# Row sums and edge counts in one stage, and the second edge sort as scatters

## The chip, the cores and the metric

The kernel runs on one core of a Trainium2 chip. The metric is the device time of one execution in microseconds (us). Before the change it is 6079.27 us, the median of three runs (6077.58 to 6081.87).

## The reference

The program is a chain of four graph layers, each with a mixture-of-experts layer behind it, on 3125 nodes of 256 features with 50,000 edges (`src`, `dst`, `edge_weight`). The change touches what is done with the edges:

```python
# layer 0: a weighted sum of rows (the kernel sums first and multiplies by W behind it)
h = jnp.einsum('nd,od->no', x, W)
msgs = edge_val[:, None] * h[edge_col]
out = jax.ops.segment_sum(msgs, edge_row, num_segments=N_NODES)
# layer 1: three GCN layers, layer 2: one; both over the unweighted graph with self-loops
norm = (dinv[src] * dinv[dst])[:, None]
agg = segment_sum(t[src] * norm, dst, num_segments=N)
# layer 3: attention over the edges, by dst
e = leaky_relu(s_src[src] + s_tgt[tgt], 0.2)
agg = segment_sum(proj[src] * attn[:, :, None], tgt, num_segments=n)
```

Layer 0's `x` is the layer norm of the input, its rows and columns are `src` and `dst`. So layer 0 needs the edges in order of their `src`, with weights; layers 1 and 2 only need to know how many edges run between two nodes; layer 3 needs the edges in order of their `dst`.

## The kernel before, in words

Nodes lie in 25 tiles of 128 (NT = 25, NP = 3200 with padding). The program is a sequence of stages, each with a block of instructions for every engine and a barrier at its end (L88). Inside a stage each engine runs its own instructions in the order in which they are written, and semaphores join them. The stages that matter here, in order:

- **First sort** (`sort_edges`, 75 to 470 us). Edges are brought into the order of their `src` tile: each edge gets a slot (lane, column) in a list of 128 lanes by 416 columns (ST), and GpSimd writes edges into that list in DRAM by 240 indirect scatters (L334). At the end the list is read back as `s_gi` (the row to fetch), `s_kl` (lane of the owner in its tile) and `s_wl` (weight); `s_own` names the tile of each column.
- **Row sums** (`aggregate`, L727 to L831). 26 turns over a ring of 16 columns, in two halves of 8 (RING, HALF). GpSimd gathers 128 rows of the table per column (L749). VectorE makes a weighted one-hot of the owners (L759), TensorE multiplies (L816, fp32, four PSUM buffers), VectorE adds the product to the tile of the sums `t_sb` (L788). The tiles' numbers are loaded into registers, 8 per half (L723). At a half's end VectorE copies the next 8 columns of indices (L790), which lets GpSimd go on.
- **Second sort** (`SecondSort`, L185 to L253), inside the same loop. For each of 400 columns of edges, VectorE makes a one-hot of the slot's lane scaled by the edge (L215), ScalarE one of its column (L227, L229), and TensorE multiplies the two into one PSUM tile (L236, fp32, 416 wide). At the end VectorE unpacks that tile into `d_gi` and `d_kl`, the list by `dst` that layer 3 uses.
- **Counting** (`tally_edges`, L854 to L1055). 122 groups of 4 columns of the first list (`Tally.ROWS`, `GROUPS`). VectorE loads four column numbers into registers (L973) and makes one-hots for each: `ty_ohr` 512 wide (L977) and `ty_ohl` 896 wide (L978). TensorE counts them into 7 PSUM banks (L1043, bf16, 28 matmuls per group), ScalarE casts the banks to uint16 (L1015), VectorE adds them to the running sum of the groups so far (`step`, L985), and SyncE stores that sum to `counts` in DRAM. Behind the loop a search lists the nodes with too many edges (`find_heavy`).
- **Dense layers** (`dense_layers`, L1059 on; three layers in one stage at 2113 to 2628 us, one at 3450 to 3639). SyncE loads two rows of `counts` per step, VectorE subtracts them (L1236), TensorE multiplies the difference with the node features in two halves (L1285, L1286). GpSimd only issues: the gathers for heavy nodes (L1115 to L1117, L1132), the store of their excess (L1120) and 25 stores of the table per layer (L1130).
- **Routing** (`route`, the one that ends at 2896 us) has a shared expert; GpSimd adds its bias there (L1480) and nothing else.

Of the kernel before, what the change touches and what calls it, by code (L numbers as in the profile page):

```python
# [17 lines left out]
P = 128  # L18
# [166 lines left out]
class SecondSort:  # L185


    HALVES = EC // HALF

    def __init__(self, ph, k, lists):  # L190
        self.k, self.lists = k, lists
        self.cleared, self.hot, self.away, self.stood, self.drawn, self.listed, self.chain, self.passed = (
            ph.sem("ss_" + n) for n in ("cleared", "hot", "away", "stood", "drawn", "listed", "chain", "passed"))
        self.zero = ph.sb("ss_zero", [EP, ST], BF16)
        self.lanes, self.tiles = ph.sb("ss_lanes", [EP, 2, HALF, P]), ph.sb("ss_tiles", [EP, 2, HALF, ST])
        self.row, self.none, self.lane = (ph.sb("ss_" + n, [P, ST]) for n in ("row", "none", "lane"))
        self.row_i, self.part = ph.sb("ss_row_i", [P, ST], I32), ph.sb("ss_part", [P, ST], I32)
        self.sums = ph.ps("ss_sums", [P, 512])

    def clear(self, v):  # L200

        v.memset(self.zero[:, :], 0.0).then_inc(self.cleared, 1)

    def begin(self, pe):

        pe.wait_ge(self.cleared, 1)
        pe.matmul(self.sums[:, 0:ST], self.zero[:, 0:P], self.zero[:, :], start=True, stop=False).then_inc(self.drawn, 2)

    def lane_hots(self, v, m, b):

        k = self.k
        v.wait_ge(self.drawn, m + 1)
        for j in range(HALF):
            col = m * HALF + j
            v.tensor_scalar(self.lanes[:, b, j, :], k.iota[0:EP, 0:P], k.edge_lane[:, ds(col, 1)], k.edge_value[:, ds(col, 1)],  # L215
                            ALU.is_equal, ALU.mult).then_inc(self.hot, 1)

    def tile_hots(self, a):

        k = self.k  # L220
        with a.Fori(0, self.HALVES // 2) as i:
            for b in range(2):
                m = 2 * i + b
                a.wait_ge(self.drawn, m + 1)
                a.sem_inc(self.passed, 1)
                for j in range(HALF):
                    a.activation(self.tiles[:, b, j, :], k.iota[0:EP, 0:ST], ACT.Abs, bias=k.edge_tile[:, ds(m * HALF + j, 1)]).then_inc(self.away, 1)  # L227
                a.wait_ge(self.away, m * HALF + HALF)
                a.activation(self.tiles[:, b, :, :], self.tiles[:, b, :, :], ACT.Relu, bias=k.ones[0:EP, 0:1], scale=-1.0).then_inc(self.stood, 1)  # L229

    def column(self, pe, m, b, j):

        if j == 0:
            pe.wait_ge(self.stood, m + 1)
        pe.wait_ge(self.hot, m * HALF + j + 1)
        mm = pe.matmul(self.sums[:, 0:ST], self.lanes[:, b, j, :], self.tiles[:, b, j, :], start=False, stop=False)  # L236
        if j == HALF - 1:
            mm.then_inc(self.drawn, 1)

    def end(self, pe):  # L240

        pe.matmul(self.sums[:, 0:ST], self.zero[:, 0:P], self.zero[:, :], start=False, stop=True).then_inc(self.listed, 1)

    def write(self, v):

        c = Chain(v, self.chain)
        gi, kl, _, _ = self.lists
        c(v.memset(gi[:, ST:SP_], 0))
        c(v.memset(kl[:, ST:SP_], -1.0))
        v.wait_ge(self.listed, 1)  # L250
        unpack(v, c, self.sums[:, 0:ST], self.row[:, :], self.none[:, :], self.lane[:, :], self.row_i[:, :], self.part[:, :])
        c(v.scalar_tensor_tensor(kl[:, 0:ST], self.none[:, :], -float(P), self.lane[:, :], ALU.mult, ALU.add))
        c(v.scalar_tensor_tensor(gi[:, 0:ST], self.none[:, :], float(DEAD + 1), self.row[:, :], ALU.mult, ALU.add))  # L253

def sort_edges(nc, k, x, keys, wt, ns, by_src, by_dst, rec, vrow_dram, table, eps=1e-5):


    with Phase(nc, "es") as ph:
# [37 lines left out]
        with nc.Block() as b:  # L296
# [40 lines left out]
            def _(v):  # L337
# [98 lines left out]
                for i in range(2, C):  # L436
# [25 lines left out]
                    elif i == PLACE0:  # L462
                        place(1, k.edge_lane[:, 0:EC], tile_f[:, :])
                        c(v.tensor_scalar(k.edge_tile[:, 0:EC], tile_f[:, :], -1.0, None, ALU.mult))
                        owners(1, by_dst)
                    elif i == PLACE0 + 1:
                        c(v.tensor_copy(slot[:, :], keys[0][:, :]))
                        c(v.scalar_tensor_tensor(slot[:, :], slot[:, :], float(P), lo[:, 1, :], ALU.mult, ALU.add))
                        c(v.tensor_scalar(k.edge_value[:, 0:EC], slot[:, :], 1.0, None, ALU.add))
                    elif i == PLACE0 + 2:  # L470
                        for m in (k.edge_lane, k.edge_tile, k.edge_value):
                            c(v.memset(m[:, EC:EC + HALF], 0.0))
# [252 lines left out]


def aggregate(nc, name, k, lists, table, acc, clear, second=None):  # L727

    gi, kl, wl, own = lists
    iters = ST // RING  # L730
    with Phase(nc, name) as ph:
        staged, landed, passed = ph.sem("staged"), ph.row_dmas(RING, 16 * iters), ph.sem("passed")
        oh_ready, summed, added = ph.sem("oh"), ph.sem("summed"), ph.sem("added")
        ix = ph.sb("ix", [P, RING], U32)
        rows, oh = ph.sb("rows", [P, RING, D]), ph.sb("oh", [P, RING, P])
        NB = 4
        pa = ph.ps("pa", [P, NB, 512])
        sort = SecondSort(ph, k, second) if second is not None else None
        split = SecondSort.HALVES // 2 if sort else 0
        with nc.Block() as b:  # L740
            @b.gpsimd
            def _(g):
                with g.Fori(0, iters) as i:
                    for j in range(RING):
                        if j % HALF == 0:

                            g.wait_ge(staged, 2 * i + j // HALF + 1)
                            g.sem_inc(passed, 1)
                        g.indirect_dma_start(rows[:, j, :], None, table,  # L749
                                             bass.IndirectOffsetOnAxis(ap=ix[:, j:j + 1], axis=0)).then_inc(landed[j].sem, 16)  # L750

            def one_hots(v, first, h):

                for j in range(h * HALF, (h + 1) * HALF):
                    col = first + j
                    if wl is None:
                        ins = v.tensor_scalar(oh[:, j, :], k.iota[:, 0:P], kl[:, ds(col, 1)], None, ALU.is_equal)
                    else:
                        ins = v.tensor_scalar(oh[:, j, :], k.iota[:, 0:P], kl[:, ds(col, 1)], wl[:, ds(col, 1)],  # L759
                                              ALU.is_equal, ALU.mult)  # L760
                    ins.then_inc(oh_ready, 1)

            @b.vector
            def _(v):
                number = [v.alloc_register(f"{name}_tile{j}") for j in range(HALF)]
                v.tensor_copy(ix[:, 0:HALF], gi[:, 0:HALF]).then_inc(staged, 1)
                v.tensor_copy(ix[:, HALF:RING], gi[:, HALF:RING]).then_inc(staged, 1)
                if clear:
                    v.memset(acc[:, :, :].rearrange("p k n -> p (k n)"), 0.0).then_inc(added, NB)
                else:  # L770
                    v.sem_inc(added, NB)
                one_hots(v, 0, 0)
                if sort:
                    sort.clear(v)
                    sort.lane_hots(v, 0, 0)

                def sweep(i, sorting):
                    for h in range(2):

                        tiles = load_tiles(v, number, own, i * RING + h * HALF)  # L780
                        one_hots(v, i * RING + (RING if h else 0), 1 - h)
                        if sorting:
                            sort.lane_hots(v, 2 * i + h + 1, 1 - h)
                        for j in range(h * HALF, (h + 1) * HALF):
                            tile = tiles[j % HALF]
                            v.wait_ge(summed, i * RING + j + 1)
                            v.wait_ge(added, i * RING + j + NB)
                            v.tensor_tensor(acc[:, :, ts(tile, P)], acc[:, :, ts(tile, P)],  # L788
                                            pa[:, j % NB, 0:D].rearrange("p (k n) -> p k n", k=KD), ALU.add).then_inc(added, 1)
                        v.tensor_copy(ix[:, h * HALF:(h + 1) * HALF], gi[:, ds(i * RING + RING + h * HALF, HALF)]).then_inc(staged, 1)  # L790

                if split:
                    with v.Fori(0, split) as i:
                        sweep(i, True)
# [2735 lines left out]
```

## Time and profile before

| | us |
|---|---|
| median of three runs | 6079.27 |
| the profiled execution | 6082.15 |
| its span | 6079.7 |
| row sums with second sort, then counting | 470 to 1726 |
| three dense layers | 2113 to 2628 |
| routing with the shared expert, from GpSimd's bias on | 2708 to 2896 |
| the fourth dense layer | to 3639 |

Over the span TensorE is busy 77%, VectorE 58%, ScalarE 42%, GpSimd 28%. Such a share is an average over some thirty stages, and an engine with a low share can still be the last one in a stage. A row of a timeline gives start, length, engine, line, operation and operands, and in brackets how long the engine had been idle before and what released it. A group of the lines view gives busy time and mean length over all its instructions, and then the idle time ahead of them.

### The profile page before, as it was taken

What the parts mean: (1) busy time and instruction counts of PE and PEld (TensorE: products, weight loads), DVE (VectorE), ACT (ScalarE), POOL (GpSimd) and SP (SyncE); (2) the same over time, 40 slices, a digit from 0 to 9 for tenths busy, and PEclk for the clock granted to TensorE, in tenths of its full rate; (3) what the DMA queues carried; (4) which work ended last, traced back from release to release, by engine and by line L of the source; (5) the groups of instructions that cost most, each with busy time, mean ns of one, the idle gap of its engine ahead of it and who ended that gap; (6) DMA issues with size and microseconds to landing.
All of it is one profiled execution on the core that took longest, in us unless ns stands there. A gap on an engine that the chain in (4) does not pass through costs nothing. (4 is left out here: it accounts for less than half of the span.)

```text
span 6079.7 us, 90698 instructions
## 1 busy us (share of the span) xinstructions
PE 4711.4 (77%) x22757; PEld 3384.5 (56%) x22758; DVE 3516.8 (58%) x7692; ACT 2539.5 (42%) x6026; POOL 1725.7 (28%) x1678
## 2 busy tenths in 40 slices
PE   5947997999969599989999394946656666565886
PEld 3525665444448499977888392733234444342486
DVE  9936777888765388752000566143689999746011
ACT  6956774666623200112233101313455566522343
POOL 4876775000001201010111300453344444200012
PEclk9988998999979799989999696967667777786998
DMA  1113333333326445520566430744244444500055
GB/s 32 20 7 91 101 101 83 151 151 151 151 99 195 140 119 152 142 74 1 182 199 188 133 107 23 226 156 133 57 114 137 133 136 133 147 24 31 0 187 167
DMA packets 413994, 694.54 MB, mean 114 GB/s; under 512 B 74082, under 2 KB 308908, under 8 KB 413324
## 3 DMA queue, kind: packets, MB, share of 16 engines
q1 hardware_dynamic: 332284, 493.64, 25.2%
q0 software_dynamic: 77040, 194.50, 11.7%
q10 hardware_dynamic: 4512, 4.46, 0.3%
q8 instruction: 79, 1.29, 0.1%
q14 instruction: 79, 0.65, 0.0%
HBM read 512.35 MB, written 179.77 MB: 114 GB/s over the span
## 5 line engine op out<-in xcount | busy, mean ns | idle before, releaser
L1832 POOL DMA_INDIRECT e_xb<-table,source x188 | 182.0, 968 | 2209.1 <-issue 1749.6
L1285 PE MATMUL a_pa<-a_diff,a_high 128*128 128x320 f32 (+1 forms) x2000 | 609.1, 319 | 179.4 <-DVE a_low L1193 174.1
L1043 PE MATMUL ty_pc<-ty_ohr,ty_ohl 128*128 128x512 bf16 (+1 forms) x3416 | 662.4, 357 | 2.0 <-DVE ty_ohl L978 2.0
L2719 POOL DMA_INDIRECT mx_at_rows<-heads,mx_at_ix x416 | 482.4, 1160 | 622.1 <-PE mx_at_pa L2765 516.8
L1810 DVE TENSOR_TENSOR e_ys<-e_py,e_bl 128x256 f32<-128x256 f32 x188 | 79.9, 425 | 968.9 <-PE e_py L1759 968.9
L1789 ACT ACTIVATE e_h<-e_phid,e_b 128x256 f32<-128x256 f32 (+1 forms) x760 | 333.1, 438 | 687.5 <-PE e_phid L1747 668.1
L1286 PE MATMUL a_pa<-a_diff,a_low 128*128 128x320 f32 (+1 forms) x2000 | 592.3, 311 | 0.0
L1015 ACT CAST ty_new<-ty_pc 128x512 uint16<-128x512 f32 x854 | 449.8, 542 | 267.2 <-PE ty_pc L1043 267.2
L1747 PE MATMUL e_phid<-e_xt,e_w 128*128 128x256 f32 (+1 forms) x2800 | 525.0, 345 | 2.9 <-ACT e_xt L1777 2.9
L1759 PE MATMUL e_py<-e_wl,e_h 128*128 128x256 f32 x2288 | 512.4, 379 | 0.0
L1043 PEld LDWEIGHTS ty_pc<-ty_ohr,ty_ohl 128*128 128x128 bf16 x3416 | 314.3, 98 | 350.1 <-DVE ty_ohl L978 3.6
L1747 PEld LDWEIGHTS e_phid<-e_xt,e_w 128*128 128x128 f32 x2800 | 463.5, 194 | 53.7 <-issue 4.6
L1285 PEld LDWEIGHTS a_pa<-a_diff,a_high 128*128 128x128 f32 (+1 forms) x2000 | 378.8, 189 | 188.9 <-DVE a_low L1193 176.6
L1236 DVE TENSOR_TENSOR a_diff<-a_cu 128x640 fp32r<-128x640 uint16 x480 | 392.5, 824 | 119.7 <-PE a_pa L1286 91.0
L2765 PE MATMUL mx_at_pa<-mx_at_rows,mx_at_oh 128*128 128x260 f32 x832 | 296.5, 478 | 208.3 <-DVE y_sb L2703 144.8
L1759 PEld LDWEIGHTS e_py<-e_wl,e_h 128*128 128x128 f32 x2288 | 424.9, 190 | 55.4 <-ACT e_h L1789 0.4
L749 POOL DMA_INDIRECT a_rows<-table,a_ix x416 | 405.5, 975 | 151.6 <-issue 122.9
L2786 ACT ACTIVATE mx_at_rows<-mx_at_rows 128x64 f32<-128x64 f32 x1664 | 406.9, 333 | 0.0
L1286 PEld LDWEIGHTS a_pa<-a_diff,a_low 128*128 128x128 f32 (+1 forms) x2000 | 379.2, 190 | 1.8
L816 PEld LDWEIGHTS a_pa<-a_oh,a_rows 128*128 128x128 f32 x1664 | 249.1, 193 | 200.1 <-issue 184.5
L236 PE MATMUL a_ss_sums<-a_ss_tiles,a_ss_lanes 125*128 125x416 f32 x800 | 348.0, 516 | 6.4 <-ACT a_ss_tiles L229 6.4
L334 POOL DMA_INDIRECT rec<-es_recs,es_tgt x240 | 312.0, 1300 | 131.3 <-issue 131.0
(643 smaller groups left out, 8484.3 us busy)
## 6 DMA issues: line engine op xcount, KB each, us to landing
counts<-ty_snap SPq DMA_DIRECT2D x123, 800.0 KB, 3.3
a_cu<-counts SPq DMA_DIRECT2D x500, 160.0 KB, 2.3
mx_work<-bc SPq DMA_DIRECT2D x160, 320.0 KB, 3.5
e_w<-in_L_ffn_W SPq DMA_DIRECT2D x33, 1024.0 KB
e_wl<-in_L_ffn_W SPq DMA_DIRECT2D x32, 1024.0 KB, 8.0
e_wl<-in_L_ffn_Wd SPq DMA_DIRECT2D x32, 1024.0 KB, 5.4
ybuf<-e_ys POOLq DMA_DIRECT2D x78, 256.0 KB, 5.7
e_w<-in_L_ffn_w SPq DMA_DIRECT2D x16, 1024.0 KB
```

Of the source, the lines that this page charges most:

```text
L236: mm = pe.matmul(self.sums[:, 0:ST], self.lanes[:, b, j, :], self.tiles[:, b, j, :], start=False, stop=False)
L749: g.indirect_dma_start(rows[:, j, :], None, table, bass.IndirectOffsetOnAxis(ap=ix[:, j:j + 1], axis=0)).then_inc(landed[j].sem, 16)
L1015: a.copy(new[:, u % 2, q * WIDE:q * WIDE + w], pc[:, q, 0:w]).then_inc(taken, 1)
L1043: mm = pe.matmul(pc[:, q, 0:w], ohl[:, h, j, ts(q, P)], ohr[:, h, j, 0:w], start=j == 0, stop=j == ROWS - 1)
L1236: ins = v.tensor_tensor(diff[rows, m % DIFFS, :], cu[rows, s % R, :], cu[rows, (s - 1) % R, :], ALU.subtract)
L1285: pe.matmul(pa[:, q, 0:H], high[rows, s, ts(q // 2, P)], moving, start=s == 0, stop=False)
L1286: mm = pe.matmul(pa[:, q, 0:H], low[rows, s, ts(q // 2, P)], moving, start=False, stop=s == NT - 1)
L1747: mm = pe.matmul(phid[:, (offs[l] + f) % NB, 0:size], ws[l][:, sl, q, f * P:(f + 1) * P], src, start=q == 0, stop=q == kt - 1)
L1759: mm = pe.matmul(py[:, (s * NR + n) % 2, 0:D], hs[-1][:, q, n * P:(n + 1) * P], wls[:, s, q, :], start=q == 0, stop=q == KL - 1)
L1789: a.activation(hs[l][:, f, :], phid[:, (offs[l] + f) % NB, 0:size], hidden[l][2], bias=bs[l][:, sl, f:f + 1]).then_inc(hact, 1)
L2719: g.indirect_dma_start(self.rows[:, h * STEP + j, :], None, self.table, bass.IndirectOffsetOnAxis(ap=self.ix[:, h, j:j + 1], axis=0)).then ...
L2786: ins = a.activation(part, part, ACT.Identity, scale=self.rows[:, j, D + q:D + q + 1])
```

## The change

1. `aggregate` and `tally_edges` become one stage, `sum_and_count` (phase "at"). One loop of 26 turns works on two halves of 8 columns each; with each half come 3 groups of 3 columns of the counting (156 groups for 122 of 4). A half is four pairs of columns. For each pair VectorE issues two or three pairs of counting one-hots, two weighted one-hots, one running sum in three pairs of the four, and two additions; TensorE issues five or six counting steps (three matmuls each) and then the two columns' products. The counting takes 7 of the 8 PSUM banks, so the row sums keep one bank, in two halves, in place of four banks. Column numbers are loaded three at a time, tile numbers two at a time.
2. The second sort leaves TensorE, VectorE and ScalarE. `sort_edges` now writes the slot and the edge of each entry (`edge_to`, `edge_rec`), and `SecondList` moves them by 400 indirect scatters on GpSimd into a DRAM list: 240 in the three-layer dense stage (80 per layer), 85 in the routing stage, 75 in the fourth layer's dense stage, where the list is also read back. At most 16 are outstanding.

VectorE in the loop of row sums before (`a_` is that phase, `a_pa` the product, `t_sb` the sums):

```order
L790 COPY a_ix<-s_gi 128x8
L723 TENSOR_LOAD s_own
L724 ISA
L759 TENSOR_SCALAR a_oh<-iota,s_kl,s_wl 128x128 x8
L788 ISA
L788 TENSOR_TENSOR t_sb<-t_sb,a_pa 128x2x128
L788 ISA
L788 TENSOR_TENSOR t_sb<-t_sb,a_pa 128x2x128
L788 ISA
L788 TENSOR_TENSOR t_sb<-t_sb,a_pa 128x2x128
```

VectorE in the merged loop, the second pair of a half (`at_snap` is the running sum, `at_pc` the PSUM banks, `y_sb` holds the cast counts):

```order
L844 TENSOR_SCALAR at_ohr<-at_near,at_right 128x512
L845 REGISTER_ALU
L845 TENSOR_SCALAR at_ohl<-at_near,at_left 128x896
L850 TENSOR_SCALAR at_oh<-iota,s_kl,s_wl 128x128 x2
L869 TENSOR_TENSOR at_snap<-at_snap,y_sb 128x3200
L706 TENSOR_LOAD s_own
L707 ISA
L858 ISA
L858 TENSOR_TENSOR t_sb<-t_sb,at_pc 128x2x128
L858 ISA
L858 TENSOR_TENSOR t_sb<-t_sb,at_pc 128x2x128
```

Eight one-hots and eight additions in a row have become pairs, and the counting's instructions and two kinds of register loads stand between them.

GpSimd in the three-layer dense stage before:

```order
L1115 DMA y_sb<-table,heavy 80x256
L1117 DMA a_ends<-counts,heavy 80x3200 x2
L1118 IOTA a_column_i 80x640
L1120 DMA excess<-a_ends 16x3200
L1130 DMA table<-y_sb 128x256 x25
L1132 DMA y_sb<-table,heavy 80x256
L1130 DMA table<-y_sb 128x256 x25
L1132 DMA y_sb<-table,heavy 80x256
```

And now (`rec_dst` is the new list in DRAM):

```order
L1048 IOTA a_column_i 80x640
L206 MEMSET d_gi 128x16
L207 MEMSET d_kl 128x16
L208 MEMSET a_sl_empty 128x416
L209 MEMSET a_sl_empty 128x416
L211 DMA rec_dst<-a_sl_empty 128x832
L222 DMA rec_dst<-edge_rec,edge_to 53248x2 x80
L1052 DMA excess<-a_ends 16x3200
L1063 DMA table<-y_sb 128x256 x25
L1065 DMA y_sb<-table,heavy 80x256
L222 DMA rec_dst<-edge_rec,edge_to 53248x2 x80
```

Each batch of 80 scatters stands behind a gather or an IOTA and ahead of the next layer's stores; the third batch, behind the last gather, is the last thing on the queue.

The diff, cut to its core:

```diff
+class SecondList:
+    def scatter(self, g, columns):
+        k = self.k
+        for n in range(self.sent, self.sent + columns):
+            h, c = n // HALF % 2, self.columns[n]
+            if n % HALF == 0 and n >= RING:
+                self.placed[h].wait(g, 16 * HALF * (n // RING))
+                g.sem_inc(self.onward, 1)
+            g.indirect_dma_start(self.rec, bass.IndirectOffsetOnAxis(ap=k.edge_to[:, c:c + 1], axis=0), k.edge_rec[:, c, :], None).then_inc(self.placed[h].sem, 16)
+        self.sent += columns
...
 class Tally:
-    ROWS = 4
-    GROUPS = (N_EDGES + NT * P * ROWS) // (P * ROWS)
+    ROWS = 3
+    GROUPS = 2 * (ST // RING) * ROWS
-    RING = 4
+    RING = 3
...
+def sum_and_count(nc, k, lists, table, acc, counts):
+    PAIRS = tuple((j, j + 1) for j in range(0, HALF, 2))
+    TURN = ROWS * BANKS
+    STEPS_BEFORE = tuple(TURN * (c + 1) // len(PAIRS) for c in range(len(PAIRS)))
+    AHEAD = ((1, (0, 1, 2)),), ((2, (0, 1)),), ((2, (2,)), (3, (0,))), ((3, (1, 2)),)
+    LAG = 2
...
+                def half(i, h, start=0, end=False):
+                    n = (2 * i + h) * ROWS
+                    columns = {}
+                    for c, pair in enumerate(PAIRS):
+                        for ahead, which_rows in AHEAD[c]:
+                            if not (end and ahead == ROWS):
+                                u = ahead % ROWS
+                                if u not in columns:
+                                    columns[u] = group_columns(n + ahead, u)
+                                hots(n + ahead, u, columns[u], which_rows)
+                        if c + 1 < len(PAIRS):
+                            one_hots(i, h, PAIRS[c + 1])
+                        elif not end:
+                            one_hots(i + h, 1 - h, PAIRS[0])
+                        if c in (1, 2) and start != 1:
+                            step(2 * i + h - 1, c, again=not start)
+                        elif c == 3:
+                            step(2 * i + h, 0, again=start != 1)
+                        add(i, h, pair)
+                    v.tensor_copy(ix[:, h * HALF:(h + 1) * HALF], gi[:, ds(i * RING + RING + h * HALF, HALF)]).then_inc(staged, 1)
...
+                with pe.Fori(0, iters) as i:
+                    for h in range(2):
+                        step = 0
+                        for c, pair in enumerate(PAIRS):
+                            while step < STEPS_BEFORE[c]:
+                                s, q = divmod(step, BANKS)
+                                count((2 * i + h) * ROWS + s, s, q)
+                                step += 1
+                            add_up(i, h, pair)
...
 def dense_layers
                     g.iota(column_i[:, :], pattern=[[1, W]], base=0, channel_multiplier=0).then_inc(chain, 1)
+                    second.fill(g, ph)
+                    second.scatter(g, columns[0])
                     g.wait_ge(chain, 2 + 6 * NG)
...
                     g.indirect_dma_start(k.y[0:SHOWN, NT - 1, :], None, table, bass.IndirectOffsetOnAxis(ap=k.heavy[:, 0:1], axis=0)).then_inc(met.sem, 16)
+                    second.scatter(g, columns[l])
+                second.finish(g)
+                if not first:
+                    second.collect(g, ph)
...
                     sh.bias(g)
+                    second.begin(ph, columns)
+                    second.scatter(g, columns)
+                    second.finish(g)
...
-        aggregate(nc, "a0", k, by_src, table, k.t, True, by_dst)
-        tally_edges(nc, k, by_src, counts)
+        sum_and_count(nc, k, by_src, table, k.t, counts)
+        second = SecondList(nc, k, by_dst, dram("rec_dst", (P * ST, 2), I32))
```

## Rows read from the trace of the kernel before

**Rows 1.** Stretches: us; busy us (count) of PE, PEld, DVE, ACT, POOL; clock; DMA.

```profile
480.00:1010.00 530.00, 476.22 (x2420) 330.45 (x2420) 384.55 (x1267) 371.72 (x450) 391.52 (x409) 0.99 0.34 101
1050.00:1710.00 660.00, 660.00 (x3414) 313.88 (x3412) 522.52 (x1093) 449.23 (x853) 0.00 (x0) 1.00 0.36 149
2725.00:2896.00 171.00, 164.20 (x724) 131.53 (x722) 38.76 (x81) 35.34 (x67) 0.00 (x0) 0.98 0.00 1
3466.00:3639.00 173.00, 170.24 (x1100) 167.04 (x1100) 126.81 (x204) 8.56 (x25) 0.00 (x0) 0.99 0.42 116
```

**Rows 2.** Groups by line, row sums: count, busy us, mean ns, idle.

```profile
L749 POOL DMA_INDIRECT a_rows<-table,a_ix x416 | 405.5, 975 | 151.6 <-issue 122.9 <-DVE a_ix L790 17.7 <-DVE a_ix L767 11.0
L236 PE MATMUL a_ss_sums<-a_ss_tiles,a_ss_lanes 125*128 125x416 f32 x800 | 348.0, 516 | 6.4 <-ACT a_ss_tiles L229 6.4
```

**Rows 3.** Groups by line, counting stage: matmuls, wide casts.

```profile
L1043 PE MATMUL ty_pc<-ty_ohr,ty_ohl 128*128 128x512 bf16 (+1 forms) x3416 | 662.4, 357 | 2.0 <-DVE ty_ohl L978 2.0
...
L1015 ACT CAST ty_new<-ty_pc 128x512 uint16<-128x512 f32 x732 | 429.3, 587 | 267.2 <-PE ty_pc L1043 267.2
```

**Rows 4.** VectorE timeline, one counting group: first one-hot, running sum.

```profile
1299.32 0.35 DVE L977 TENSOR_SCALAR ty_ohr<-ty_near,ty_right 128x512 bf16<-128x512 f16 x1 [1.07 <-PE ty_pc L1043]
...
1301.83 1.82 DVE L985 TENSOR_TENSOR ty_snap<-ty_snap,ty_new 128x3200 uint16<-128x3200 uint16 x1
```

**Rows 5.** Timeline: first and last instructions of the two stages.

```profile
469.83 0.17 DVE L766 COPY a_ix<-s_gi 128x8 uint32<-128x8 uint32 x1 [1.29 <-PEq L88]
471.35 5.39 DVE L769 MEMSET t_sb<- 128x6400 f32 x1 [1.27 <-issue]
...
1031.69 1.39 DVE L904 MEMSET ty_snap<- 128x1600 uint32 x1 [1.37 <-PEq L88]
1046.58 0.35 DVE L977 TENSOR_SCALAR ty_ohr<-ty_near,ty_right 128x512 bf16<-128x512 f16 x1 [0.80 <-DVE final L939]
...
1703.41 0.15 DVE L945 COPY ty_lanes<-ty_pm 128x1 f32<-128x1 f32 x1
...
1725.67 0.40 SPq L1866 DMA_DIRECT2D t_w<-in_L_gnn_WT  x1
```

**Rows 6.** Timeline, row sums: one-hots, an addition, matmuls of four columns.

```profile
476.66 1.95 DVE L759 TENSOR_SCALAR a_oh<-iota,s_kl,s_wl 128x128 f32<-128x128 f32 x8
...
703.88 0.42 DVE L788 TENSOR_TENSOR t_sb<-t_sb,a_pa 128x256 f32 x1 [0.21 <-DVE t_sb L788]
706.95 2.14 DVE L759 TENSOR_SCALAR a_oh<-iota,s_kl,s_wl 128x128 f32<-128x128 f32 x8 [0.58 <-issue]
...
1006.41 1.95 PE L816 MATMUL a_pa<-a_oh,a_rows 128*128 128x128 f32 x16
```

**Rows 7.** The register load of tile numbers: ns min/median/max.

```profile
L723 DVEq TENSOR_LOAD <-s_own x52: 594/597/857, 479.7 to 1013.6; - x52
```

**Rows 8.** One fp32 one-hot line, first sort: ns min/median/max.

```profile
L404 DVE TENSOR_SCALAR t_sb<-iota,es_lane,es_val_s x160: 327/336/776, 75.5 to 385.3; 125x128 f32<-125x128 f32 x160
```

**Rows 9.** GpSimd timeline, first sort: two scatters beside VectorE, the last.

```profile
138.78 2.75 POOL L334 DMA_INDIRECT rec<-es_recs,es_tgt  x1 [0.30 <-issue]
...
145.09 2.01 POOL L334 DMA_INDIRECT rec<-es_recs,es_tgt  x1 [0.30 <-issue]
...
458.74 1.19 POOL L334 DMA_INDIRECT rec<-es_recs,es_tgt  x1 [0.30 <-issue]
```

**Rows 10.** Timeline of the three dense layers and their end.

```profile
2298.21 0.55 POOL L1120 DMA_DIRECT2D excess<-a_ends  x1 [180.18 <-DVE a_ends L1214]
2327.49 1.40 POOL L1132 DMA_INDIRECT y_sb<-table,heavy  x1 [2.24 <-DMA table<-y_sb]
2495.43 0.95 POOL L1132 DMA_INDIRECT y_sb<-table,heavy  x1 [1.76 <-DMA table<-y_sb]
2541.84 0.83 DVE L1236 TENSOR_TENSOR a_diff<-a_cu 128x640 fp32r<-128x640 uint16 x1 [0.35 <-PE a_pa L1286]
2626.77 1.41 ACT L1171 COPY t_sb<-a_pa 128x320 f32<-128x320 f32 x4 [28.00 <-PE a_pa L1286]
```

More of the change, by code:

```diff
@@ L182, in unpack @@
     c(v.tensor_copy(row, part))
[L185 to L209, printed above, removed]
-        k = self.k
[L212 to L246, printed above, removed]
-        gi, kl, _, _ = self.lists
[L248 to L253, printed above, removed]
@@ L995, in _ @@
[L995 to L1002 removed]
+                v.memset(acc[:, :, :].rearrange("p k n -> p (k n)"), 0.0).then_inc(added, LAG)
+                numbers = [[v.alloc_register(f"at_column{s}_{j}") for j in range(ROWS)] for s in range(ROWS)]
@@ new lines, in _, with group_columns, hots @@
+                tile_numbers = [v.alloc_register(f"at_tile{j}") for j in range(2)]
+                def group_columns(n, u):
+                    v.load(numbers[u], column[0:1, ds(n * ROWS, ROWS)])
+                    return [v.snap(r, min_val=0, max_val=SP_ - 1) for r in numbers[u]]
+                def hots(n, u, columns, which_rows):
+                    v.wait_ge(counted, BANKS * n + BANKS)
+                    for j in which_rows:
+                        v.tensor_scalar(ohr[:, u, j, :], near[:, 0:WIDE], right[:, ds(columns[j], 1)], None, ALU.is_equal).then_inc(hot, 1)
+                        v.tensor_scalar(ohl[:, u, j, :], near[:, :], left[:, ds(columns[j], 1)], None, ALU.is_equal).then_inc(hot, 1)
@@ new lines, in _ @@
+                hots(0, 0, group_columns(0, 0), range(ROWS))
+                one_hots(0, 0, PAIRS[0])
+                half(0, 0, start=1)
+                half(0, 1, start=2)
+                with v.Fori(0, iters - 2) as i:
+                    half(i + 1, 0)
+                    half(i + 1, 1)
+                half(iters - 1, 0)
+                half(iters - 1, 1, end=True)
+                for u in (1, 2):
+                    step(2 * iters - 1, u)
+                c(v.tensor_scalar(order[:, :], order[:, :], lanes[:, 0:1], None, ALU.add))
@@ new lines, in add_up @@
+                def add_up(i, h, pair):
+                    for j in pair:
+                        col, slot = i * RING + h * HALF + j, h * HALF + j
+                        landed[slot].wait(pe, 16 * i + 16)
+                        pe.wait_ge(oh_ready, col + 1)
+                        pe.wait_ge(added, i * RING + h * HALF + pair[0] + LAG)
+                        for q in range(KD):
+                            mm = pe.matmul(sums[j % 2][:, q * P:(q + 1) * P], rows[:, slot, q * P:(q + 1) * P], oh[:, slot, :], start=True, stop=True)
+                        mm.then_inc(summed, 1)
@@ L1056, in _, with dense_layers @@
                 mm.then_inc(ranked, 1)
-def dense_layers(nc, name, k, counts, excess, table, layers, first=True):
+def dense_layers(nc, name, k, counts, excess, table, layers, second, columns, first=True):
     W, R, DIFFS, EARLY, LATE, BEHIND = NP // NG, 5, 4, 3, 8, 10
@@ L1083, in dense_layers @@
             whole, own, near_by = ph.sb("whole", [SHOWN, W]), ph.sb("own", [SHOWN, W]), ph.sb("near_by", [SHOWN, W], F32R)
+        second.begin(ph, sum(columns))
         wsb, bb = ph.sb("w", [P, len(turned), KD, D]), ph.sb("bb", [P, len(turned), D])
```

368 lines of the change are left out of this document (146 added, 222 removed).

## The prediction

> **What bounds the kernel now.** I read the page's shares first. VectorE is busy 58% of the span and GpSimd 28%, so neither bounds the whole; what the change is worth has to be read in the stages that it touches. The table by stretches comes next [rows 1]. In the edge stage with the row sums (480 to 1010 us) TensorE is busy 476 of 530 us; in the counting stage (1050 to 1710) it is busy all 660 us, while VectorE has 523 and GpSimd nothing to do. The granted clock is 0.99 to 1.00 in both, so this is TensorE at its 2.4 GHz level. Both stages are TensorE-bound, and each has engines with room that the other would use. The groups by line say what fills TensorE: 348 us of fp32 matmuls 416 wide, which are the second sort and nothing else [rows 2], and 662.4 us of counting matmuls [rows 3]. The VectorE timeline of the counting stage confirms it: four pairs of one-hots, one running sum, then 1.07 us idle until TensorE has ended a group [rows 4].
>
> The two stages run from 469.83 to 1725.67 [rows 5], 1255.8 us. Everything below is against that piece of the profiled execution (6082.2 us in all, 2.9 above the median of the three runs).
>
> **The merged stage: which engine is left as the bound.** It turns 52 times over half a ring: 8 columns of row sums and 3 groups of 3 rows of counting.
>
> TensorE per half: 9 counting rows at 662.4/488 = 1.357 us [rows 3] is 12.2; 8 columns at 1.95/4 = 0.49 [rows 6] is 3.9; in all 16.1 us. The second sort's 348 us are gone.
>
> VectorE per half: 9 pairs of one-hots at (1301.83 - 1299.32)/4 = 0.63 [rows 4], 5.65; 3 running sums at 1.82 less some overlap, 5.4 [rows 4]; 8 weighted one-hots at 2.14/8 = 0.27, 2.1; 8 additions, which now go in twos: 0.63 from the first to the second (0.42 and the 0.21 that it waits for the one before), then 0.34, so 4 x 0.97 = 3.9 [rows 6]; the copy of indices 0.2. Together 17.3 us, already more than TensorE. So VectorE becomes the bound, and TensorE, whose five or six counting steps stand ahead of each pair of columns, is hidden behind it.
>
> Two costs come on top, and I bound both.
> - Register loads: 7 per half at 0.60 [rows 7]. They add nothing where a long instruction is running ahead of them (the running sum stands ahead of three of the four tile loads). Directly behind an addition the next instruction came 0.58 us late [rows 6]; that holds for the loads of columns at the first two pairs, and in part for the two that stand behind a short one-hot. I take 1.5 us; the ends are 0 and 4.2 (7 x 0.60).
> - GpSimd's gathers beside VectorE: 8 per half. The trace never shows a gather beside these bf16 one-hots. A train of eight fp32 one-hots took 2.14 us beside gathers and 1.95 in the train that ran nearly alone [rows 6], some 0.1 us per gather. In the sort stage a 0.34-us one-hot took up to 0.78 beside a scatter, 0.43 late [rows 8]. So 8 gathers cost 0 to 3.5 us, with 0.85 the value nearest to the row of the same instruction.
>
> T = 17.3 + 1.5 + 0.85 = 19.6 us per half. The stage: what stands ahead of the first one-hots of the counting now (1046.58 - 1031.69 + 1.37 = 16.3 us [rows 5]), the clearing of the sums 5.4 [rows 5] and the first group's one-hots 1.9 make 23.5; 52 x 19.6 = 1019; the tail, from the first step of the search for heavy nodes to the next stage 1725.67 - 1703.41 = 22.3 [rows 5], of which some 3 us were the last store's landing and now lie beside that search, 19. In all 1062 against 1255.8: **-194 us**.
>
> ScalarE casts 3 x 7 banks at no more than 0.587, 12.3 us per half [rows 3], and loses what it did for the second sort, which is all of its 372 us in the first stretch [rows 1]; GpSimd has 8 x (0.95 + 0.30) = 10 us [rows 2], up to some 15 if it is held by three running sums. Both fit under 19.6.
>
> **The second sort as 400 scatters.** One takes 1.19 + 0.30 us undisturbed, up to 2.01 + 0.30 beside VectorE's scans and one-hots, and 2.75 + 0.30 once [rows 9]. Where they are put:
> - 85 in the routing stage: once GpSimd has added its bias, it has 171 us with nothing to do, and VectorE is busy only 39 of them [rows 1]; 85 x 1.49 = 127: hidden.
> - 75 in the fourth layer's dense stage, of 173 us [rows 1]: 135 at 1.8 each and some 8 for reading the list back and two copies: hidden, by 30 us.
> - 240 in the three-layer dense stage, 80 in each layer. The first 80 lie in GpSimd's 180 us wait for the excess [rows 10]. The second 80 lie ahead of the third layer's 25 table stores in GpSimd's queue and go by unseen up to about 1.85 us each. The last 80 begin behind the gather that ends at 2496.4 and the stage ended at 2628 [rows 10], so they have 131 us and room for 1.62 each. VectorE subtracts counts there 0.83 of every 1.18 us [rows 10], an instruction with two inputs, like those beside which scatters took 2 us, but with 0.35-us gaps. I take 1.8: 144 us and a last landing, **+15 us**. The ends: 0 at 1.49, and at 2.31 what the rival of the scatters below gives.
>
> In the first sort's stage VectorE loses seven short instructions and gains four; that stage ends on GpSimd's own scatters, the last at 458.74 [rows 9], so this is nothing.
>
> Sum: 6082 - 194 + 15 = 5903 for the profiled execution, **5900 us** against the median.
>
> **A rule that speaks against it.** What the rows show is in the bound on contention: 0.1 us per gather for the fp32 one-hots, 0.43 at most [rows 6, 8]. The Trainium skill (SBUF — State Buffer, "Who interferes with whom") says that a tensor_scalar in a two-port mode and a GpSimd operation hold a shared port pair for the whole instruction, and that the loser fully blocks. By that rule each gather could hold VectorE for all of its length. As a mechanism of this kernel: 8 x 0.95 = 7.6 us per half in place of 0.85, T = 26.4, stage 1415, +159 + 15, so about 6253. The rows bear out the waiting but a fraction of its length, so I give it 3 in 100.
>
> **Rivals.**
> - *Full overlap.* The loads hide and the gathers cost nothing: T = 17.3 to 17.8, the stage 942 to 968, the last scatters at 1.6 each: 5766 to 5792. For it: TensorE needs only 16.1, so nothing else holds the loop. Against: the 0.58 us behind the additions is plainly there in the loop of before [rows 6].
> - *Scatters outlast the dense layers.* At 2.31 each the second 80, which begin behind the gather that ends at 2328.9 [rows 10], end at about 2514, and the third layer's stores and its gather of heavy rows queue behind them (25 stores of some 0.55 us, gather near 2530), then 185 us more: the stage ends near 2718, +91, and the fourth layer's +9. Time about 5986. For it: the rows of 2.01 and 2.75 [rows 9]. Against: the gaps of 0.35 us after each subtraction.
> - *GpSimd becomes the bound and the kernel is slower.* Place: the gathers of the merged stage, held by VectorE's running sums and one-hots. The kernel is slower once the stage passes 1255.8 - 15, that is T = (1240.8 - 42.5)/52 = 23.0, 2.88 us per gather and its issue. At the row of 2.75 + 0.30 [rows 9] it is 24.4 per half, the stage 1311, the kernel near 6150. For it: the gathers of half a ring can be asked for only when an index copy at the end of a half releases them. Against: only 3 of the some 30 VectorE instructions of a half are as long as that one's neighbour, and beside one-hots and additions a gather took 0.975 on average [rows 2].
>
> **How the numbers follow.** Forecast (VectorE bounds, T 18 to 22, scatters up to +40): 0.59, its own range 5815 to 6025. Scatters outlast: 0.17. Full overlap: 0.12. GpSimd bound: 0.06. Ports fully blocked: 0.03. Something that just eats the gain (T near 23): 0.03. A measurement of this kernel can tell about 0.2%, 12 us. Faster than that 0.88, the same 0.04, slower 0.08. The range from 5790 (full overlap with the loads half covered) to 6025 (T = 22) leaves the slower cases and the best end of full overlap outside.
>
> **What would show it.** Right: in the merged stage VectorE is busy or loading registers nearly all the time, and TensorE shows gaps that end on one-hots or on additions; a half takes 18 to 22 us; the last scatters of the three-layer stage end after its last matmul by 0 to 40 us; routing and the fourth layer keep their lengths. Wrong: additions that wait for TensorE or for a gather in most pairs; gathers over 2 us; one-hots much longer than 0.35 and 0.45; the granted clock under 0.9 in the merged stage, whose matmuls now stand in gaps; a dense stage longer by more than 40 us.

## The result

| | median, us | runs | against before |
|---|---|---|---|
| before | 6078.4 | 8 | |
| after | 6028.5 (6021.8 to 6031.4) | 8 | 0.9915, 95% interval 0.9904 to 0.9926 |

The kernel is faster by 50 us, not by the 179 that were forecast, and the time lies 3.5 us outside the range. The profiled execution of after has a span of 6020.0 us, 59.6 less than that of before (the profiled one of before was 4 us above its median, that of after 7 below). Distances between the stages' barriers say where:

| stage | before | after | change | forecast |
|---|---|---|---|---|
| row sums and counting | 1255.9 | 1193.1 | -62.8 | -194 |
| three dense layers | 515.8 | 523.9 | +8.1 | +15 |
| routing with the shared expert | 198.0 | 201.1 | +3.1 | 0 |
| fourth dense layer | 189.8 | 191.3 | +1.5 | 0 |
| all others | | | -9.5 | 0 |

The others differ by under 3 us each; between two of the profiles below such an untouched stage differs by up to 6 us. So the miss is in the merged stage, 131 us of it.

The table by stretches for some 50 halves of the merged loop of after (columns as in [rows 1]):

```profile
510.00:1640.00 1130.00, 913.26 (x4814) 512.05 (x4813) 828.28 (x1926) 491.82 (x1064) 443.47 (x400) 0.95 0.44 157
```

TensorE, busy all the time in the counting stage of before [rows 1], is busy 81% here and its granted clock is 0.95. VectorE, which was to be the bound, is busy 73%: 302 us in which it did nothing. From one index copy to the next a half takes 22.4 us, where 19.6 were forecast. The timeline of VectorE in one half shows the holes, the instructions between them left out:

```profile
1023.64 0.17 DVE L890 COPY at_ix<-s_gi 128x8 uint32 x1
1026.29 0.35 DVE L844 TENSOR_SCALAR at_ohr<-at_near,at_right 128x512 bf16<-128x512 f16 x1 [2.48 <-PE at_pc L958]
...
1029.37 0.42 DVE L858 TENSOR_TENSOR t_sb<-t_sb,at_pc 128x256 f32 x1 [0.22 <-DVE t_sb L858]
1030.75 0.35 DVE L844 TENSOR_SCALAR at_ohr<-at_near,at_right 128x512 bf16<-128x512 f16 x1 [0.96 <-PE at_pc L958]
...
1035.53 0.45 DVE L845 TENSOR_SCALAR at_ohl<-at_near,at_left 128x896 bf16<-128x896 f16 x1
1037.97 0.35 DVE L844 TENSOR_SCALAR at_ohr<-at_near,at_right 128x512 bf16<-128x512 f16 x1 [1.99 <-issue]
```

There are three holes per half, here 2.48, 0.96 and 1.99 us, together 5.4, each in front of the first one-hot of a counting group. The view of waits adds them up over the same stretch, 259.7 us in all or 5.2 per half (who waited for whom: us in total, times, the longest):

```profile
DVE at_ohr L844 <- PE at_pc L958: 164.1, 104, 2.5
...
DVE at_ohr L844 <- issue: 95.6, 49, 2.0
```

That names TensorE for two holes of three. But the group for which these one-hots wait had been ended by TensorE 10 to 13 us before the hole began, so the cause is another one. What stands at just these three places is the register load of a group's three column numbers (L838). Its row, durations in ns as minimum, median and maximum:

```profile
L838 DVEq TENSOR_LOAD <-at_column x156: 740/1900/2348, 483.3 to 1632.0; - x156
```

The forecast took 0.60 us for a load, from the row of the tile numbers [rows 7]. These take 1.95 us at the first pair, 0.75 at the second and 2.27 at the third (medians over the loop), and the first one-hot starts 0.36 us after the end of its load at all three (medians too). The load of the first hole above ran from 1024.03 to 1025.92, the one-hot starts at 1026.29:

```profile
L838 DVEq TENSOR_LOAD <-at_column x1: 1896/1896/1896, 1024.0 to 1024.0; - x1
```

What differs is seen in the table by stretches, for the three loads of the half above (first, second, third; the last three numbers are the clock, the DMA engines' busy share and GB/s):

```profile
1024.00:1026.00 2.00, 1.76 (x15) 1.21 (x13) 0.00 (x0) 1.93 (x5) 1.08 (x2) 1.00 0.91 371
1029.60:1030.40 0.80, 0.80 (x8) 0.55 (x5) 0.19 (x1) 0.00 (x0) 0.71 (x1) 1.00 0.39 97
1035.30:1037.60 2.30, 2.16 (x13) 1.46 (x14) 0.68 (x3) 2.30 (x6) 0.00 (x0) 1.00 0.96 334
```

The 16 DMA engines are busy 91% and 96% in the slow loads and 39% in the quick one. A running sum ends shortly before the first and the third load, and its store of 800 KB is under way; no running sum stands ahead of the second. That leaves two questions: is it the loads that make the holes, and is it the store that makes the loads slow?

### The profile page after: what moved, and what is told of

It is laid out like the page before. It is cut to its first block and busy times, and to the rows that moved or that the text cites. A ratio compares the mean times of both kernels' runs of the same rounds, so it can differ in the third digit from the quotient of the medians.

```text
span 6020.0 us, 88195 instructions
## 1 busy us (share of the span) xinstructions
PE 4501.3 (75%) x21815; PEld 3257.1 (54%) x21816; DVE 3446.7 (57%) x7256; ACT 2223.9 (37%) x5814; POOL 2348.6 (39%) x2086
## 5 line engine op out<-in xcount | busy, mean ns | idle before, releaser
L958 PE MATMUL at_pc<-at_ohr,at_ohl 128*128 128x512 bf16 (+1 forms) x3276 | 745.8, 370 | 191.6 <-ACT y_sb L939 96.1
L939 ACT CAST y_sb<-at_pc 128x512 uint16<-128x512 f32 (+1 forms) x1092 | 506.9, 567 | 743.5 <-DVE at_snap L869 538.9
L773 POOL DMA_INDIRECT at_rows<-table,at_ix x416 | 464.6, 1117 | 684.3 <-DVE at_ix L890 570.5
L958 PEld LDWEIGHTS at_pc<-at_ohr,at_ohl 128*128 128x128 bf16 x3276 | 321.7, 101 | 559.2 <-DVE at_ohl L845 157.9
L222 POOL DMA_INDIRECT rec_dst<-edge_rec,edge_to x400 | 557.5, 1394 | 129.3 <-issue 118.1
L1687 PE MATMUL e_phid<-e_xt,e_w 128*128 128x256 f32 (+1 forms) x2800 | 523.9, 345 | 2.9 <-ACT e_xt L1717 2.9
L2705 PEld LDWEIGHTS mx_at_pa<-mx_at_rows,mx_at_oh 128*128 128x128 f32 x832 | 159.0, 223 | 317.4 <-DVE y_sb L2643 153.5
```

The lines of the kernel that those rows point to most:

```text
L222: g.indirect_dma_start(self.rec, bass.IndirectOffsetOnAxis(ap=k.edge_to[:, c:c + 1], axis=0), k.edge_rec[:, c, :], None).then_inc(self.pla ...
L773: g.indirect_dma_start(rows[:, j, :], None, table, bass.IndirectOffsetOnAxis(ap=ix[:, j:j + 1], axis=0)).then_inc(landed[j].sem, 16)
L939: a.copy(new[:, u, q * WIDE:q * WIDE + w], pc[:, q, 0:w]).then_inc(taken, 1)
L958: mm = pe.matmul(pc[:, q, 0:w], ohl[:, u, j, ts(q, P)], ohr[:, u, j, 0:w], start=j == 0, stop=j == ROWS - 1)
L1687: mm = pe.matmul(phid[:, (offs[l] + f) % NB, 0:size], ws[l][:, sl, q, f * P:(f + 1) * P], src, start=q == 0, stop=q == kt - 1)
L2705: pe.matmul(self.pa[:, j % 2, 0:ROW], self.oh[:, h * STEP + j, :], self.rows[:, h * STEP + j, :], start=True, stop=True).then_inc(self.sum ...
```

## Experiments

### The loads moved behind the running sums

The columns of the groups are loaded directly behind a running sum, whose 1.8 us cover the load, and long before their use, in two loads per half (of six and of three numbers) in place of three of three:

```diff
-                                if u not in columns:
-                                    columns[u] = group_columns(n + ahead, u)
+                                if u not in columns:
+                                    columns[u] = group_columns(u)
...
                         elif c == 3:
                             step(2 * i + h, 0, again=start != 1)
+                        if c == 1 and not end:
+                            load_columns(n + 3, 0, 1)
+                        elif c == 2 and not end:
+                            load_columns(n + 5, 2)
                         add(i, h, pair)
...
```

> The changed kernel with the loads of column numbers moved: each is issued directly behind a running sum, half a turn before its use, and not in front of the one-hots that need it. Theory (the half of 22.3 us is 17.3 us of VectorE work and some 5 us in which VectorE stands behind three column loads of 1.9, 0.75 and 2.3 us): a half takes 17.3 to 18.2 us, the merged stage 935 to 985 us in place of 1193, the kernel 5770 to 5820. Rival 1 (VectorE really waits for TensorE there, as the gap's releaser says, and TensorE for ScalarE's casts, which wait for the running sum): the gaps stay or move behind other instructions, a half stays over 20.5 us, the kernel over 5930.

Measured: 5790.5 us (5786.5 to 5791.6), 0.9519 of before (0.9503 to 0.9535). A half takes 17.6 us, the stage 952.6. Again some 50 halves in the table by stretches, and from the groups by line over the same stretch the two with idle time in front (after the bar busy us and mean ns, after the second the idle time and what ended it):

```profile
510.00:1400.00 890.00, 824.77 (x4817) 486.39 (x4816) 829.01 (x1926) 490.90 (x1062) 491.26 (x400) 1.00 0.57 198
```

```profile
L860 DVE TENSOR_TENSOR t_sb<-t_sb,at_pc 128x256 f32 x404 | 168.7, 418 | 47.7 <-DVE t_sb L860 40.4 <-PE at_pc L976 0.4 <-issue 0.2
L846 DVE TENSOR_SCALAR at_ohr<-at_near,at_right 128x512 bf16<-128x512 f16 x456 | 159.9, 351 | 13.1 <-PE at_pc L966 10.7
```

VectorE does the same 829 us of work in 890 us in place of 1130. The idle time in front of the one-hots falls from 259.7 us (164.1 and 95.6 above) to 13.1, and the name of TensorE goes with it, so that name was wrong. Rival 1 has fallen, and the 17.3 us of work per half that the prediction added up from single rows stand.

### The stores moved behind the loads

The order of VectorE is that of after; SyncE waits with two of three stores per half until a one-hot behind the next load is done:

```diff
+                    if after and u < 2:
+                        sp.wait_ge(hot, 2 * ROWS * ROWS * i + (26, 38)[u])
...
                     sp.dma_start(counts[ds(n * P, P), :], snap[:, u, :]).then_inc(stored[u], 16)
```

> The changed kernel with two of the three stores of the running sum per half issued later, when the next column load is through; order and place of the loads are unchanged. Theory A (a column load is slow because the 800 KB store of the running sum is reading the same memory meanwhile): the loads in front of the first and third pair fall from 1.9 and 2.3 us to 0.75 as the second pair's already is, a half takes 19.5 to 20 us, the kernel 5885 to 5915. Theory B (they are slow by their place in the instruction stream, or beside GpSimd's gathers, or because three values are loaded): they keep 1.9 and 2.3 us and the kernel is within 10 us of 6028.

Measured: 5911.4 us (5904.9 to 5912.3), 0.9714 (0.9698 to 0.9730), and a half of 20.0 us. The row of the loads:

```profile
L847 DVEq TENSOR_LOAD <-at_column x156: 740/756/1615, 486.1 to 1515.8; - x156
```

The loads at the first and third pair fall to 0.75 us without being moved; the one at the second pair, which now has a store beside it, rises from 0.75 to 1.07. Theory B has fallen: with the place, the gathers and the number of values as in after, a load is quick once no store runs beside it.

The store alone is not the whole price, though. In before, VectorE loads four column numbers at a time beside the same store of 800 KB. The row of these loads, and the stretch of the one at 1203.43:

```profile
L973 DVEq TENSOR_LOAD <-ty_column x122: 338/608/866, 1045.9 to 1694.7; - x122
```

```profile
1203.43:1204.04 0.61, 0.61 (x5) 0.29 (x3) 0.61 (x3) 0.35 (x1) 0.00 (x0) 1.00 0.95 378
```

The DMA engines are as busy as beside the slow loads of after. Of the 122 loads 117 ran like that, with a median of 0.61 us; the first four, ahead of any store, took 0.34. In after a load of three numbers takes 0.75 away from the store and 1.95 or 2.27 beside it, and the tile loads of two numbers (L706) 0.54 and 1.32. So loads of three and of two pay 0.8 to 1.5 us beside a store, a load of four 0.27. The change went from four rows per group to three, so it may have made its own loads dear; no run loads four numbers at a time in the merged loop, and this part of the cause stays open.

### Which part of the store

The column numbers lie in partition 0. If a load were held by reads of its own partition, it would help to delay only the small part of the store that reads there:

```diff
-                        sp.dma_start(counts[ds(n * P, P), :], snap[:, u, :]).then_inc(stored[u], 16)
+                    sp.dma_start(counts[ds(n * P + FEW, P - FEW), :], snap[FEW:P, u, :]).then_inc(stored[u], 16)
+                    if after and u < 2:
+                        sp.wait_ge(hot, 2 * ROWS * ROWS * i + (26, 38)[u])
...
+                    sp.dma_start(counts[ds(n * P, FEW), :], snap[0:FEW, u, :]).then_inc(stored[u], 16)
```

With `FEW = 16`:

> The changed kernel, with the store of the running sum cut in two: partitions 16 to 127 are stored at once, as before, and only partitions 0 to 15, an eighth of the bytes, go behind the next column load as in the run with late stores. The register loads read a tile in partition 0. Theory P (a load is held by the store's reads of the same few partitions): the loads fall to 0.75 us though seven eighths of the store still run beside them, a half takes 19.5 to 20.2 us, the kernel 5890 to 5925. Theory Q (any large store beside a load holds it, whichever partitions it reads): the loads stay at 1.7 to 2.3 us and the kernel is within 25 us of 6028.

Measured: 6025.2 us (6021.6 to 6026.6), 3 us under after, and the loads at 1.83, 0.75 and 2.10 us (first, second, third pair). Theory P has fallen: the reads of partitions 0 to 15 alone do not hold the load. One third-pair load of this run lasts from 1035.1 to 1037.2, and the store that began beside it goes on until 1038.4:

```profile
1035.10:1037.20 2.10, 1.96 (x13) 1.34 (x14) 0.65 (x3) 2.10 (x5) 0.00 (x0) 1.00 0.97 259
1037.20:1038.40 1.20, 1.20 (x7) 0.57 (x6) 0.84 (x3) 0.34 (x2) 0.00 (x0) 1.00 0.66 250
```

So a load does not wait until the store beside it has ended. With `FEW = 64`, half of the bytes late (one execution):

> As the run in which partitions 0 to 15 are stored late, with 64 partitions at once and 64 late: half of the bytes run beside the loads at the first and third pair, and the other half beside other work. Theory D (a load waits for as long as the 16 DMA engines are busy with packets that are already queued, whichever they are): the loads at the first and third pair, 1.82 and 2.10 us with 700 KB ahead of them, fall to 0.75 to 1.5 us, a half comes to 20 to 21.5 us, the kernel to 5925 to 5990. Theory F (any store of the running sum in flight adds a fixed amount): they stay at 1.7 to 2.2 us, the kernel at 6015 to 6030.

Measured: 5991.8 us, and the row of the loads:

```profile
L849 DVEq TENSOR_LOAD <-at_column x156: 742/1458/1914, 482.5 to 1600.9; - x156
```

At the first pair they take 1.45 and 1.77 us by turns, at the third 1.50, at the second, which now has a late half beside it, 1.19 (median). This lies between the two theories: at the third pair half of the excess over 0.75 is gone, at the first some 30%. But half of the bytes is not half of the time: here the DMA engines were busy 2.1 us with a store of 64 partitions, as long as with the whole store in after (2.15 us), at little more than half the rate:

```profile
1009.36:1011.48 2.12, 2.12 (x17) 1.52 (x15) 0.18 (x1) 1.37 (x4) 1.43 (x2) 1.00 0.97 207
```

So this run does not separate bytes from time. Whether a load queues behind packets or each of its own reads is slowed stays open; that it is not a fixed amount per store is shown.

### Only the scatters

Row sums and counting as two stages, four rows to a group as before, and the second sort as in after (the diff against after, cut to its core):

```diff
-        sum_and_count(nc, k, by_src, table, k.t, counts)
+        aggregate(nc, "a0", k, by_src, table, k.t, True)
+        tally_edges(nc, k, by_src, counts)
```

> Only half of the change: the second sort as scatters, row sums and counting as two stages as before, four rows to a group. Without the second sort a column of row sums is bound by GpSimd's gather, 0.95 + 0.30 us: 416 x 1.25 = 520 us and some 20 around it in place of 562; counting stays 694. With 11 us more in the dense and routing stages the kernel would be 6060 to 6072. Then of the 50 us that the change brought some 15 come from the scatters and 35 from the merging. Rival (the second sort filled only idle time, nothing else is faster without it): row sums stay at 555 to 562 and the kernel is at 6078 to 6090.

Measured: 6072.7 us (6066.2 to 6076.5; 0.9983, 0.9973 to 0.9992), just above the upper end of what was expected. The stage of row sums takes 541.8 us in place of 561.8, the three dense layers and the routing 11 us more. So of the 50 us of the change about 10 come from the scatters, and the merging some 40. With the loads moved, the merged stage takes 952.6 us against 541.8 + 693.4 here, so merging could bring 280. The table by stretches, the matmuls and the gathers in the stage of row sums of this run:

```profile
480.00:990.00 510.00, 444.85 (x1612) 352.82 (x1612) 279.37 (x860) 0.00 (x0) 386.92 (x405) 0.56 0.35 104
```

```profile
L798 PE MATMUL a_pa<-a_oh,a_rows 128*128 128x128 f32 x1636 | 452.0, 434 | 151.1 <-DVE a_oh L741 92.5 <-DMA a_rows<-table,a_ix 26.3 <-DVE t_sb L770 15.1
L731 POOL DMA_INDIRECT a_rows<-table,a_ix x413 | 395.9, 959 | 125.8 <-issue 113.0 <-DVE a_ix L772 12.8
```

The matmuls in the trace of before:

```profile
L816 PE MATMUL a_pa<-a_oh,a_rows 128*128 128x128 f32 x1664 | 261.8, 280 | 52.0 <-DVE t_sb L788 47.4 <-DMA a_rows<-table,a_ix 4.6
```

With 348 us of matmuls taken away [rows 2], TensorE was still busy for 445 of 510 us: its granted clock was 0.56 in place of 0.99, and the same matmuls took 434 ns in place of 280. GpSimd's gathers set the pace, at 1.25 us a column, as the expectation had it: GpSimd waited for another engine for only 12.8 us.

### Fewer scatters in the last dense layer

On top of the moved loads:

```diff
-        dense_layers(..., second, (80, 80, 80))
+        dense_layers(..., second, (80, 80, 65))
-        route(..., second=second, columns=85)
+        route(..., second=second, columns=100)
```

> As the first run, and 65 scatters in the third dense layer in place of 80, 100 in the routing stage in place of 85. If the 8 us by which the three-layer dense stage is longer are its last scatters (80 at 1.71 us against 131 us of room), 15 fewer end 25 us earlier and the stage is back at 516 us; routing has 43 us free and takes 22 of them. So 6 to 9 us under the first run. Rival (the scatters slow VectorE's subtractions and TensorE with them): the stage keeps most of its 8 us and the kernel is within 3 us of the first run.

Measured: 5780.5 us (5776.7 to 5784.9; 0.9500, 0.9484 to 0.9516), 10 us under the run with moved loads, a little more than expected. The three dense layers go from 524.5 to 515.2 us, the length of before; routing takes 201.6. In the timelines, GpSimd's last scatter is now ahead of ScalarE's last copies of that stage:

```profile
2308.51 1.72 POOL L222 DMA_INDIRECT rec_dst<-edge_rec,edge_to  x1 [0.30 <-issue]
...
2325.06 1.41 ACT L1116 COPY t_sb<-a_pa 128x320 f32<-128x320 f32 x4 [27.99 <-PE a_pa L1231]
```

In after it was behind them (the first row is the gather in front of the 80):

```profile
2428.84 1.04 POOL L1065 DMA_INDIRECT y_sb<-table,heavy  x1 [1.97 <-DMA table<-y_sb]
...
2559.91 1.41 ACT L1108 COPY t_sb<-a_pa 128x320 f32<-128x320 f32 x4 [27.99 <-PE a_pa L1223]
...
2565.42 1.19 POOL L222 DMA_INDIRECT rec_dst<-edge_rec,edge_to  x1 [0.30 <-issue]
```

### A one-hot between two additions

What idles longest on VectorE after the loads is the second addition of a pair behind the first (40.4 us above). On top of the run before, the second weighted one-hot of the next pair is put between the two:

```diff
                         v.wait_ge(summed, first + len(pair))
+                        if j == pair[1]:
+                            between()
                         v.wait_ge(added, i * RING + h * HALF + j + LAG)
```

> The run with moved loads and 65 scatters (5780.5 us), and in every pair the second weighted one-hot of the next pair stands between the two additions. The second addition waits 0.22 us for the first in that run, four times a half; with an instruction of 0.26 us between them that wait is covered: 0.8 us per half, 42 us over 52 halves, the kernel 5735 to 5750. Rival (TensorE, with 16.1 us of work per half against 17.5, becomes the bound when VectorE comes to 16.7, as its columns wait for both additions of the pair before): half of the gain or less, 5755 to 5780.

Measured: 5734.4 us (5733.5 to 5736.7; 0.9427, 0.9411 to 0.9442), a half of 16.75 us. VectorE's timeline of one pair:

```profile
1004.01 0.42 DVE L862 TENSOR_TENSOR t_sb<-t_sb,at_pc 128x256 f32 x1
1004.35 0.47 DVE L852 TENSOR_SCALAR at_oh<-iota,s_kl,s_wl 128x128 f32<-128x128 f32 x1
1004.60 0.42 DVE L862 TENSOR_TENSOR t_sb<-t_sb,at_pc 128x256 f32 x1
1004.93 0.35 DVE L846 TENSOR_SCALAR at_ohr<-at_near,at_right 128x512 bf16<-128x512 f16 x1
```

The wait is gone, and the one-hot takes its place. This is the fastest of the versions, 294 us under after.

## Why the prediction was wrong

- **That TensorE bounds both stages, and VectorE the merged one:** right, though in the row sums GpSimd's gathers were only 20 us behind TensorE (541.8 against 561.8). With its loads out of the way, VectorE is busy 93% of the merged loop and TensorE's 16.1 us fit behind it.
- **17.3 us of VectorE work per half:** right; 17.6 were measured once nothing else stood in the way.
- **Register loads, 1.5 us with ends at 0 and 4.2: the step that failed.** The holes in front of the one-hots measure 5.2 us per half, above the upper end, and moving the loads gave back 22.4 - 17.6 = 4.8 us per half, 240 us of the stage. I took the duration from one row [rows 7], 594 to 857 ns, and set the upper end at seven such loads. Those loads take eight numbers, and no store of a running sum runs beside them. In the merged stage the column loads take three numbers, and two of three stand right behind the running sum whose store has just been issued. The row of before nearest to that is L973 above, and it gives the same 0.61 us beside the store: the forecast carried a price over to a load of another size, for which before has no row beside that store. Two other rows of before, on TensorE's queue and on SyncE's, show that a load can take 2 to 3 us, with the stretch of the longest one on TensorE's queue:

```profile
L723 PEldq TENSOR_LOAD <-d_own x52: 587/592/1974, 4146.8 to 5215.7; - x52
```

```profile
L1106 SPq TENSOR_LOAD <-final x100: 517/1070/2843, 2113.5 to 3618.5; - x100
```

```profile
4146.00:4149.00 3.00, 0.11 (x1) 0.00 (x0) 0.00 (x0) 0.56 (x2) 0.00 (x0) 0.50 0.98 418
```

  The first one's 1974 ns fall at 4146.8, where the DMA engines are busy 98% and a store of 3200 KB out of SBUF, issued at 4142.2, is under way. The busy share alone does not do it: 16 other loads of that row lie beside DMA engines over 90% busy, and none of them took more than 0.61. With 2 us for each of the two loads behind a running sum and 0.75 for the third, a half would have been 17.3 + 4.75 + 0.85 = 22.9 us and the forecast near 6070: 42 us above the result, about the size of the contention term of the next point (52 x 0.85 = 44). The Trainium skill (DMA: Bandwidth & Descriptors, "Latency and other measured facts") gives about 600 ns as the floor of such a load. The rows do not agree with that as a floor: with no store beside it a load of four numbers took 0.34 us and one of two 0.52 to 0.55.
- **Contention with the gathers, 0.85 us:** too high. The one-hots take 356 and 452 ns beside gathers and took 349 and 448 without them, and what the moved loads leave above 17.3 is 0.3 us. The rival by which a gather blocks VectorE for its whole length has fallen: 26.4 us per half were its price. The other direction is there: a gather beside a running sum took 1.69 us in place of 0.98, as the GpSimd timeline of after shows:

```profile
1032.23 0.98 POOL L773 DMA_INDIRECT at_rows<-table,at_ix  x1 [0.30 <-issue]
1033.51 1.69 POOL L773 DMA_INDIRECT at_rows<-table,at_ix  x1 [0.30 <-issue]
```

  The Trainium skill (SBUF — State Buffer, "Who interferes with whom") has it that a VectorE instruction with two inputs in SBUF contends with a GpSimd instruction that reads SBUF. These rows agree, if a gather, which reads its indices from SBUF, is such an instruction: of the 400 gathers from 510 to 1640 us, the 75 that overlap a running sum took 1.69 us at the median and up to 2.58, the others 0.95 and at most 1.03. GpSimd had the room, as it waited 570 us for index copies, so it cost nothing.
- **What stands ahead of and behind the loop, 42.5 us:** 39 measured, 25 until the first group's one-hots were done (491.8) and 14 from the last index copy (1646.8) to the next stage. The 52 halves between took 1155 us, 22.2 each, as the first and last ones are shorter.
- **Scatters:** 1.8 us each were taken, for 80 of them 1.71 were measured, (2566.6 - 2429.9)/80; the stage is longer by 8.1 and not by 15, and the run with 65 gives it all back. Routing should have stayed as it was and is 2 to 4 us longer in every run with scatters there; the cause is open.
- **Rivals:** full overlap is nearly what the moved loads reach, by an edit that the change does not have. GpSimd as the bound and scatters that outlast the layers by 90 us did not come about. Nearest to what happened is the one without a mechanism, "Something that just eats the gain (T near 23)", with 3 in 100; T was 22.4.
- **The range:** it ended at T = 22, though the ends given for the two extra costs reach 17.3 + 4.2 + 3.5 = 25. That 17.3 with the upper end of the loads and 0.85 comes to 22.35 is chance: the holes are 5.2 and the contention 0.3. The first sign of being right, VectorE busy or loading registers nearly all the time, came true although the time did not, as it holds for loads of any length.

## What to carry to other kernels

A register load on an engine's queue has no fixed price: look for a row with as many numbers and with the same store beside it, and issue the load behind a long instruction well ahead of its use, above all where a large result is being stored meanwhile. When the profile puts an idle time down to an engine whose work was done long before, read the rows of the waiting engine's own sequencer at that moment. A sum over an engine's instructions can be right to 2% and the forecast still wrong by one price that was carried over from a load of another size with other neighbours.

## What was not expected of the hardware

- A load of three numbers into registers took 0.75 us away from the store of the running sum and mostly 1.8 to 2.35 beside it, a load of two 0.54 and 1.32, a load of four (in before) 0.34 and 0.61. Storing only seven eighths of the 800 KB beside a load of three took 0.1 to 0.2 us off, half of them 0.1 to 0.8.
- With fewer matmuls in the stage of row sums, TensorE's granted clock was 0.56 in place of 0.99, near its lower level of 1.2 GHz, and its busy share stayed at 87%: a high busy share of TensorE is no proof that it is the bound.
